# K's channels interleaved over the partitions, three stacking transfers a chunk, weighted sums half a chunk late

## What was changed

Host code reorders the columns of Wq and Wk so that channel i of the pair j of half g lies on partition 4 i + j. The stack then has high, low, high on the partitions 0, 1, 2 of every four, and the fourth holds ones (or, in three places of each half of `q_stack`, the shift and the two parts of q times bk). One transfer carries one part of all channels. The low part is made by one VectorE operation of 128 partitions into `k_lo`, and goes to the stack by a transfer too. `q_stack` is filled by transfers instead of copies, and the first maxima are taken with the stacked operands. In the loop V is projected one chunk ahead instead of two and stands ahead of K's projection, the second half of each chunk's sums runs in the next chunk's step, with two more buffers for the exponentials, and ScalarE rounds the context of chunk k+3 in the middle of a step instead of that of k+4 at its end.

```diff
-K_COPIES = 2 * GP
+PARTS = 4
 STACK = 3
             def copy_k_hi(par, copied):
-                for r in range(2):
-                    for j in range(GP):
-                        sp.dma_start(k_stack[par][32 * r:32 * r + 32, :, j, :].bitcast(F32),
-                                     k_hi[par][32 * j:32 * j + 32, :, :].bitcast(F32)).then_inc(copied, 16)
+                copy_k(k_hi, 0, par, copied)
+                copy_k(k_hi, 2, par, copied)
+            def copy_k_lo(par, copied):
+                copy_k(k_lo, 1, par, copied)
+            def copy_k(part, rows, par, copied):
+                sp.dma_start(k_stack[par][rows:P:PARTS, :, :, :].rearrange("i j g n -> i j (g n)").bitcast(F32),
+                             part[par][:, :, :].rearrange("p g n -> p (g n)").bitcast(F32)).then_inc(copied, 16)
             def stack_k(k):
                 sp.wait_ge(k_hi_done, k.c + 1)
                 wait_from(sp, scored, 4 * k.c - 4, k, 2)
                 copy_k_hi(k.par, stacked[k.par])
+                sp.wait_ge(k_lo_done, k.c + 1)
+                copy_k_lo(k.par, stacked[k.par])
...
             def step(k):                                    # TensorE
                 for i in (0, 1):
                     if k.number != 0:
                         pe.wait_ge(exped, 4 * k.c + i - 1)
                     score(k, i)
+                if k.has(1):
+                    project_v(k.later(1))
                 if k.has(2):
                     project_k(k.later(2))
                 for i in (2, 3):
                     pe.wait_ge(exped, 4 * k.c + i - 1)
                     score(k, i)
-                if k.has(2):
-                    project_v(k.later(2))
+                if k.number != 0:
+                    weigh_half(k.later(-1), 1)
                 pe.wait_ge(v_ready, k.c + 1)
-                for i in range(4):
+                weigh_half(k, 0)
+            def weigh_half(k, t):
+                for i in (2 * t, 2 * t + 1):
                     pe.wait_ge(exped, 4 * k.c + i + 1)
                     weigh(k, i, begin=(k.number == 0 and i == 0))
...
             def step(k):                                    # ScalarE
                 for i in range(4):
                     act.wait_ge(scored, 4 * k.c + i + 1)
-                    if k.number != 0:
+                    if k.number != 0 and i < 2:
                         act.wait_ge(weighed, 4 * k.c + i - 3)
-                    exp_scores(i).then_inc(exped, 1)
-                    if i == 0 and k.number == 0:
-                        high_context(k.later(3))
-                    if i == 1 and k.has(2):
-                        k_high(k.later(2))
-                if k.has(4):
-                    high_context(k.later(4))
+                    exp_scores(k.par, i).then_inc(exped, 1)
+                    if i == 1:
+                        if k.has(3):
+                            high_context(k.later(3))
+                        if k.has(2):
+                            k_high(k.later(2))
...
             def rest_of_k(par):                             # VectorE
-                for j in range(GP):
-                    pair = slice(32 * j, 32 * j + 32)
-                    last = dve.tensor_tensor(k_stack[par][64:96, :, j, :], k_ps[par][pair, :, :],
-                                             k_hi[par][pair, :, :], ALU.subtract)
-                return last
+                return dve.tensor_tensor(k_lo[par][:, :, :], k_ps[par][:, :, :], k_hi[par][:, :, :], ALU.subtract)
             def k_low(k):
                 dve.wait_ge(k_hi_done, k.c + 1)
-                wait_from(dve, scored, 4 * k.c - 4, k, 2)
+                wait_from(dve, stacked[k.par], 16 * STACK * (k.nth - 1), k, 2)
             def step(k):
+                if k.has(3):
+                    lower_context(k.later(3))
                 if k.has(1):
                     v_out(k.later(1))
-                if k.has(3):
-                    lower_context(k.later(3))
                 if k.has(2):
                     k_low(k.later(2))
...
             act.wait_ge(stacks_set, 3)                      # ahead of the loop, ScalarE
             act.wait_ge(q_hi_ready, 2)
+            stack_q(act, q_hi, 0).then_inc(q_stacked, 16)   # two transfers each
+            stack_q(act, q_hi, 1).then_inc(q_stacked, 16)
             act.wait_ge(qb_done, 1)
             act.activation(qb_hi[:, :], v_ps[0:H, 0, 0:NQ], ACT.Copy).then_inc(qb_rounded, 1)
+            stack_heads(act, BIAS_HI_ROW, qb_hi, bias_in).then_inc(bias_in, 16)   # two transfers
+            act.wait_ge(qb_split, 1)
+            stack_heads(act, BIAS_LO_ROW, qb_lo, bias_in).then_inc(bias_in, 16)
...
+            pe.wait_ge(stacked[0], 16 * STACK)              # ahead of the first maxima, TensorE
+            pe.wait_ge(q_stacked, 16 * STACK * Q_PARTS)
+            pe.wait_ge(bias_in, 32 * Q_PARTS)
```

More of the change, by code:

```diff
@@ L38 @@
 VW = 32
+PARTS = 4
 STACK = 3
-K_COPIES = 2 * GP
-ONE_ROW = 32 * STACK
-ONES = 3
+SHIFT_ROW, BIAS_HI_ROW, BIAS_LO_ROW = (PARTS * n + STACK for n in range(3))
 INNER = 512
@@ L52 @@
 LOWEST = -3e38
-Q_ON_POOL = 2
 WARM_UP = (5, 3, 5, 8)
@@ L98, in perceiver_block @@
         k_hi = [sb(f"k_hi{i}", [P, 2, CK], F32R) for i in range(2)]
-        k_stack = [sb(f"k_stack{i}", [P, 2, GP, CK], F32R) for i in range(2)]
+        k_lo = [sb(f"k_lo{i}", [P, 2, CK], F32R) for i in range(2)]
+        k_stack = [sb(f"k_stack{i}", [P, GP, 2, CK], F32R) for i in range(2)]
         v_sb = [sb(f"v_sb{i}", [P, CT, H, VW]) for i in range(2)]
         probs = [sb(f"probs{i}", [P, 8, NQ]) for i in range(4)]
+        late_probs = [t[:, :, :, :].rearrange("p a k n -> p (a k n)").rearrange("p (h q) -> p h q", q=NQ)
+                      for t in (wq_wk, wv_acc)]
         mx = sb("mx", [P, H])
@@ L166, in perceiver_block @@
         mixer_w_in = sem("mixer_w_in")
-        x_in, ident_in, side_in, wq_in, wk_in, wv_in, wo_in, mixer_in, ffn_in = (sem(n) for n in (
-            "x_in", "ident_in", "side_in", "wq_in", "wk_in", "wv_in", "wo_in", "mixer_in", "ffn_in"))
+        x_in, ident_in, wq_in, wk_in, wv_in, wo_in, mixer_in, ffn_in = (sem(n) for n in (
+            "x_in", "ident_in", "wq_in", "wk_in", "wv_in", "wo_in", "mixer_in", "ffn_in"))
         raw_in = [sem("raw_in0"), sem("raw_in1")]
@@ L180, in perceiver_block @@
         var_ready, std_ready = sem("var_ready"), sem("std_ready")
-        q_done, q_ready = sem("q_done"), sem("q_ready")
-        q_stacked_act, q_stacked_pool = sem("q_stacked_act"), sem("q_stacked_pool")
+        q_done = sem("q_done")
+        q_hi_ready, q_lo_ready, q_stacked, bias_in = (sem(n) for n in (
+            "q_hi_ready", "q_lo_ready", "q_stacked", "bias_in"))
+        stacks_set = sem("stacks_set")
         max_scored, max_read, max_turned, shift_ready, shift_in = (sem(n) for n in (
@@ L213, in perceiver_block, with probs_of @@
         dve_step, act_step = sem("dve_step"), sem("act_step")
+        def probs_of(par, i):
+            return late_probs[i - 2] if par and i >= 2 else probs[i]
         def row_on_all(name):
@@ L230, in perceiver_block, with stack_q, stack_heads @@
         h_ps = [scores[0][:, 0:256], scores[0][:, 512:768], scores[1][:, 512:768], v_ps[:, 0, :]]
+        LAST = NCH - 1
+        SIDE = [slice(P // 2 * s, P // 2 * (s + 1)) for s in range(2)]
+        def stack_q(eng, part, rows):
+            for s in range(2):
+                last = eng.dma_start(q_stack[P // 2 * s + rows:P // 2 * (s + 1):PARTS, s, :, :, :]
+                                     .rearrange("i j g n -> i j (g n)").bitcast(F32),
+                                     part[SIDE[s], :, :].rearrange("p g n -> p (g n)").bitcast(F32))
+                if s == 0:
+                    last.then_inc(q_stacked, 16)
+            return last
+        def stack_heads(eng, row, heads, landed):
+            for s in range(2):
+                at = P // 2 * s + row
+                last = eng.dma_start(q_stack[at:at + 1, s, :, :, :].rearrange("o j g n -> o (j g) n").bitcast(F32),
+                                     heads[8 * s:8 * s + 8, :].bitcast(F32))
+                if s == 0:
+                    last.then_inc(landed, 16)
+            return last
+        Q_PARTS = 2
         block = ctx.enter_context(nc.Block())
-        LAST = NCH - 1
         class Chunk:
@@ L373, in sweep @@
                         copy_k_hi(0, g_k_copied)
+                        sp.wait_ge(g_k_lo, n + (before + 1))
+                        copy_k_lo(0, g_k_copied)
                         load(n + 1)
@@ L376, in sweep @@
                     copy_k_hi(0, g_k_copied)
+                    sp.wait_ge(g_k_lo, before + NCH)
+                    copy_k_lo(0, g_k_copied)
+                sp.wait_ge(g_shift, 1)
+                load_shift(g_shift_in)
                 sweep(0)
-                sp.wait_ge(g_shift, 1)
+                sp.wait_ge(g_shift, 2)
                 load_shift(g_shift_in)
@@ L451, in weigh, with times_bk @@
                 times_probs(k.par, i, begin).then_inc(weighed, 1)
```

(124 more changed lines are left out.)

70 lines of the change are left out of this document (33 added, 37 removed).

## The program it belongs to

```python
def attention(x, ctx):                       # x (128, 256), ctx (12544, 256)
    q = split_heads(layernorm(x) @ Wq.T + bq)
    k = split_heads(ctx @ Wk.T + bk)
    v = split_heads(ctx @ Wv.T + bv)
    energy = einsum('bhqd,bhkd->bhqk', q, k) / sqrt(16)
    out = einsum('bhqk,bhkd->bhqd', softmax(energy), v)
    return x + out @ Wo.T + bo
# then: x = x + mixer(layernorm(x)); x = x + ffn(layernorm(x)), where the ffn has 10 + 10 butterfly stages
```

## Where the time went without the edit

| what | value |
|---|---|
| median of 3 executions | 423.89 us (419.76 to 428.19) |
| the profiled execution's own time, and its span | 424.74 us, 422.9 us |
| TensorE busy (PE) | 394.8 us, 93% |
| VectorE busy (DVE) | 293.2 us, 69% |
| ScalarE busy (ACT) | 270.8 us, 64% |
| GpSimd busy (POOL) | 341.4 us, 81% |
| mean granted TensorE clock | 0.984 |
| bytes moved by the DMA engines | 68.87 MB, mean 163 GB/s |
| `k_stack<-k_hi` transfers | 392 of 64.0 KB, 2.4 us from issue to landing |
| `raw<-ctx_dram` transfers | 49 of 256.0 KB, 2.9 us from issue to landing |

### Profiler output for the unedited kernel

The page is one execution under the profiler, slowest core; times in us unless marked ns, Lnnn a source line. Parts: engine busy times, 40 slices in busy tenths (PEclk is TensorE's granted clock), DMA queues, the critical chain, the costliest instruction groups (busy, mean ns, idle before and its releaser), DMA issues.

```text
span 422.9 us, 14008 instructions
## 1 busy us (share of the span) xinstructions
PE 394.8 (93%) x5419; PEld 366.0 (87%) x5419; DVE 293.2 (69%) x393; ACT 270.8 (64%) x354; POOL 341.4 (81%) x248
## 2 busy tenths in 40 slices
PE   6799999999998999999999999999799999849977
PEld 5699998899997999999899999889799999727966
DVE  4976899987985769667786679756368955124763
ACT  3867585576676686767675766676576766714731
POOL 9239999999999999999999999999899999800010
PEclk9999999999999999999999999999899999997989
DMA  7556857846746647648566567467776662790000
GB/s 183 176 149 174 229 174 193 261 117 193 213 116 195 192 136 209 199 126 209 156 171 206 150 178 204 122 203 174 142 186 158 170 203 68 185 375 6 2 0 12
DMA packets 46208, 68.87 MB, mean 163 GB/s; under 512 B 9393, under 2 KB 35681, under 8 KB 43121
## 3 DMA queue, kind: packets, MB, share of 16 engines
q1 hardware_dynamic: 42832, 46.56, 41.7%
q0 software_dynamic: 3360, 22.11, 17.0%
HBM read 42.79 MB, written 0.13 MB: 101 GB/s over the span
## 4 chain that ended last, share of the span: by engine, by line
PE 58%; DMA 14%; SPq 10%; issue 6%; DVE 6%; ACT 5%; ACTq 0%; DVEq 0%
PE scores L429 18%; PE acc L445 14%; PE v_ps L415 10%; SPq L292 10%; PE k_ps L398 9%; DMA k_stack<-k_hi 7%; DMA raw<-ctx_dram 6%; ACT probs L710 4%; DVE probs L1060 1%; PE acc L475 1%; PE k_ps L687 1%; PE k_ps L672 1%; PE acc L505 1%; PE scores L681 1%; DVE k_stack L881 1%
## 5 line engine op out<-in xcount | busy, mean ns | idle before, releaser
L710 ACT ACTIVATE probs<-scores 128x1024 f32<-128x1024 f32 x196 | 190.1, 1026 | 58.9 <-PE scores L429 58.6
L881 DVE TENSOR_TENSOR k_stack<-k_ps,k_hi 32x512 fp32r<-32x512 f32 x196 | 134.8, 688 | 55.1 <-PE scores L429 52.7
L429 PE MATMUL scores<-q_stack,k_stack 128*128 128x256 f32 x784 | 120.3, 293 | 9.0 <-ACT probs L710 4.8
L429 PEld LDWEIGHTS scores<-q_stack,k_stack 128*128 128x128 f32 x784 | 101.8, 191 | 23.3 <-issue 11.2
L1228 POOL TENSOR_TENSOR prod<-down_y,stage_w 128x1024 f32<-128x1024 f32 x40 | 97.3, 2455 | 2.3 <-DMA stage_w<-down_w_dram 1.3
L874 DVE TENSOR_TENSOR c_lo<-raw,c_hi 128x512 fp32r<-128x512 f32 x49 | 90.5, 1847 | 12.2 <-ACT c_hi L707 12.1
L1228 POOL TENSOR_TENSOR prod<-up_y,stage_w 128x1024 f32<-128x1024 f32 x40 | 97.2, 2452 | 0.9
L445 PE MATMUL acc<-probs,v_sb 128*32 128x128 f32 x3136 | 95.8, 274 | 0.0
L445 PEld LDWEIGHTS acc<-probs,v_sb 128*32 128x32 f32 x3136 | 82.6, 110 | 6.8
L707 ACT ACTIVATE c_hi<-raw 128x512 fp32r<-128x512 f32 x49 | 31.0, 632 | 52.4 <-DMA raw<-ctx_dram 51.7
L1233 POOL TENSOR_TENSOR up_y<-prod 128x512 f32<-128x512 f32 x40 | 54.0, 1371 | 1.6
(11 more groups left out here) (159 smaller groups left out, 329.5 us busy)
## 6 DMA issues: line engine op xcount, KB each, us to landing
k_stack<-k_hi SPq DMA_DIRECT2D x392, 64.0 KB, 2.4
raw<-ctx_dram SPq DMA_DIRECT2D x49, 256.0 KB, 2.9
stage_w<-up_w_dram POOLq DMA_DIRECT2D x10, 1024.0 KB, 6.6
stage_w<-down_w_dram POOLq DMA_DIRECT2D x10, 1024.0 KB, 6.2
up_y<-w_exp_dram SPq DMA_DIRECT2D x2, 512.0 KB, 5.7
down_y<-w_con_dram POOLq DMA_DIRECT2D x2, 512.0 KB, 6.0
in_w<-in_w_dram SPq DMA_DIRECT2D x1, 1024.0 KB, 6.9
dt_w<-dt_w_dram SPq DMA_DIRECT2D x1, 1024.0 KB, 7.6
```

The source lines that it names most:

```text
L429: last = pe.matmul(scores[i % 2][:, j * 2 * NQ:(j + 1) * 2 * NQ], k_stack[par][:, g, j, t * TK:(t + 1) * TK], q_stack[:, g, j, :, :], star ...
L710: return act.activation(probs[i][:, :, :].rearrange("p h q -> p (h q)"), scores[i % 2][:, :], ACT.Exp, scale=DH ** -0.5)
L881: last = dve.tensor_tensor(k_stack[par][64:96, :, j, :], k_ps[par][pair, :, :], k_hi[par][pair, :, :], ALU.subtract)
```

## Forecast, written ahead of the run

The prediction took TensorE to bound the loop, at 6.85 us a chunk. From 423.9 us it took 10 us won in the loop and added 2 us for the start, giving 416 us, range 409 to 425.

## Measured

New time over old: 1.0074, so slower.

| | before | changed |
|---|---|---|
| median | 423.5 us (20 runs, 418.38 to 428.19) | 425.1 us (20 runs, 423.76 to 427.44) |
| ratio to before | 1 | 1.0074, 95% interval 1.0049 to 1.0098 |
| span of the profiled execution | 422.9 us | 424.3 us |
| VectorE busy | 293.2 us | 188.4 us |
| bytes moved by the DMA engines | 68.87 MB | 82.09 MB |

The forecast was 416 us with a range of 409 to 425 us. VectorE lost over a third of its work and the end did not come sooner. The spread of the runs is narrower than before.

A forecast was written before the change was run, and what follows sets the result against it.

The forecast's parts named there:

- the floor: Loop: TensorE's products, nearly back to back, stay in place, so a chunk takes at least 6.85 us after the change too.
- what the old loop lost, and why: Loop, steps 1 to 47: 13 us above 46 x 6.85, from eight transfers holding SyncE's queue and late context loads.
- sums half a chunk late keep TensorE busy: Loop: delayed sums give TensorE work while the last exponentials run; counted within the 10 us won, without its own size.
- 10 of 13 us won: Loop, steps 1 to 47: the change recovers 10 of the 13 us between floor and average.
- the start: Ahead of the loop: first scores move from 24.29 to about 27 us, shorter first step returns 1 us; +2 us.
- the tail: End of the loop: the two last steps stay as long as before.
- The named rival: Loop: low part's transfer 0.3 us late every chunk, 14 us more, 440 us; chance 0.11 for slower by over 2%.

The follow-up runs named there:

- the layout alone: The changed kernel (new stack, three transfers a chunk, one low-part operation) with the loop's old order of work; 414.89 us, ratio 0.9873 to the kernel before.

## Afterwards

### Why the prediction was wrong

**The main cause.** The change is two changes that work against each other. The new stack, filled by three transfers and one low-part operation a chunk, takes the loop to its floor: with it alone, in the old order of work, the 46 chunks between the first and the last two took 314.9 us instead of 328.3, and the kernel 414.9 us against 420.6 before. The new order of work (V one chunk ahead, low context ahead of V's output, half of the sums late) gives 9.6 of these 13.4 us back: 324.5 us with both, mainly because an operation of VectorE that GpSimd stretches from 0.69 to as much as 5.36 us now stands ahead of V's output, and TensorE waits for that output six times, 7.9 us in all. With the old stack the order alone made the kernel slower, 434.4 us against 420.6. What the loop still gained, 3.9 us, is less than the longer start (+4.6 us) and the longer tail (+1.0 us).

**Right: the floor.** The prediction took 6.85 us as the time of an undisturbed chunk before and after. In the changed kernel 38 of 46 steps took 6.84 us.

**Right in the main: what the old loop lost, and why.** The 13 us above the floor were put down to eight transfer issues a chunk, which made the context load late. With the new stack alone all 13 us went. The late context load was a part of it, not the whole: in the chain of waits of the kernel before, between 60 and 350 us, the landings of context loads have 8.4%, those of the stack's own transfers 10.7% and the eight issues 12.8%. That VectorE stretched by GpSimd cost the old loop its 13 us is ruled out, by one run: the kernel before without GpSimd's products and sums still needed 327.5 us for the 46 chunks.

**Wrong: "sums half a chunk late keep TensorE busy", and 10 of 13 us won.** The prediction counted the new order of work as a gain beside the new stack, and 10 of the loop's 13 us as won; the gain of the loop was 3.9 us. It put the cost of VectorE's new order at nothing and gave no reason. In the changed kernel VectorE's operation for the low part of the context runs ahead of V's output; when it starts together with a pair of GpSimd products it lasts up to 5.36 us instead of 0.69; V's output then comes up to 1.5 us too late for the V projection of the next step, which has a single PSUM buffer. This happens in one step of seven, six waits of 1.3 us, and these six steps are 9.3 of the 10 us that the loop lies above its floor. Without GpSimd's products and sums the same kernel took, in one run, 315.6 us for the 46 chunks instead of 324.5, which shows that the stretched operation is the cause; that the page of before already had this operation at a mean of 1.85 us could have been read as a warning. The Trainium skill ("SBUF — State Buffer", section "SBUF: two separate sides") describes an exclusive lock on a port pair, by which such an operation has to wait for the whole of the other engine's. The trace agrees in that, and in the six long cases the wait spans even both of GpSimd's products: their 4.74 us and then about 0.6 us for the operation itself make up the 5.35 us. In twelve other cases VectorE waited for the first product only, and the second waited for VectorE.

**Wrong in size: the start.** It was put at +2 us up to step 1 and was +4.6. The first scores came at 30.0 us, where 27 was forecast and 24.3 was before. The first maxima need the stacked operands now, and these landed at 20.5 us, while before they were scored from K and q directly at 13.7. The prediction priced only ScalarE's eight issues, at 0.63 us each or 5.0 us; they took 7.7 us (4.48, 1.90 and 1.28), and the last landed 1.2 us behind the end of its issue, which was not in the sum. With the four issues of q's high part moved to GpSimd the maxima still began at 20.3 us, because a transfer of q's low part issued at 13.7 us took 6.5 us to land. TensorE was idle from 12.5 to 16.5 us, and its granted clock was 0.50 (1.2 GHz) from 16 to about 28 us; with dummy products that kept it at 1.00, the stretch from the first maxima to the first scores took 6.6 instead of 9.3 us. That term was not in the prediction at all.

**Wrong in size: the tail.** It was to stay as long, and grew from 10.65 to 11.63 us: the last half of the sums runs by itself and adds 0.88 us. V's projection of the last chunk (1.44 us) now falls into the last step but one and lengthens it by 0.1 us, from 5.33 to 5.43 us.

**The named rival did not come.** The low part's transfer, issued last, was to be 0.3 us late in every chunk. TensorE's products waited for it once, for 0.3 us, and its weight loads twice, 0.7 us in all; 768 KB a chunk instead of 512 KB did no harm.

**Left open.** Which part of the new order costs how much was not tried by itself: V one chunk ahead, VectorE's order, the sums half a chunk late, or the new place of the context's rounding. By the order of the code the first two are both needed for the wait that was seen; no run shows it. In the old loop the eight transfers and VectorE's four operations were only replaced together. The one profiled execution of the kernel before (424.7 us) was among its longer ones, and how much of the 13.4 us one of 420 us loses is not known. Nor was any start tried that has both the clock and the early landing.

### What to carry to other kernels

Forecast a change of several parts as several changes, and for each engine ask what its new order puts behind an operation whose length varies; the longest case of that operation, not its mean, has to fit in the slack. When a loop's time is above its floor, look at the distribution of the steps: many steps slightly late point to a feed without slack (21 of 46 steps at the floor before), one long step in seven points to two rhythms that meet (here 6.84 us a chunk against GpSimd's products). Transfers put ahead of the first useful work cost their issues, their landing (up to 6.5 us here) and then the clock that TensorE loses while it waits.

### What the hardware showed that I had not expected

- 256 KB moved from SBUF to SBUF in rows of 2 KB onto every fourth partition took 2.4 to 2.5 us from issue to landing and about 0.6 us of the queue, the same as 64 KB onto 32 neighbouring partitions before (2.4 us, 0.63 us). In time of the queue the number of transfers was the price, not their size.
- Behind the loop TensorE has a stretch that the profile calls "issue", with no work and no releaser: 6.24 us before, 5.67 us in the changed kernel, 4.56 us with the layout alone, and 0.64 us in the profiled execution with the dummy products. The DMA engines were 89%, 56% and 38% busy in the first three, with the late weights' loads, but 97% in the last, so busy DMA engines alone do not make it long. It did not decide this case, as before and after differ by 0.6 us in it; its cause was not tried. In the comparison of the changed kernel with the layout alone, the stretch behind the loop, with it and the lower clock behind it, makes 3.1 of the 10.7 us between the spans (424.3 and 413.6); the loop makes 9.6, the tail 1.0, and the start takes 2.9 back.
